# Two Fourier layers with group norm on Trainium2: the statistics of layer 1's input, cut into fewer and larger pieces

## The chip, the cores and the metric

The kernel runs on the 8 cores of one Trainium2 chip. The batch holds eight images; each core computes one image by itself, and the weights are the same for all. The metric is the device time in microseconds of the slowest core. The profile is that of one execution, on core 6, which was the slowest in it.

## The reference, cut to what matters

Each image `x` has 256 x 256 points and 64 channels. Two layers follow each other. Each normalises its input over groups of two channels (the mean and variance of a group run over all 65,536 points), sends the result through a Fourier convolution that keeps 16 x 16 modes (32 x 16 in layer 0), adds a product of the normalised input with a 64 x 64 matrix, and adds the sum to its input; layer 0 takes a silu first.

```python
def _gn(v, G=32, eps=1e-5):
    B_, H_, W_, C_ = v.shape
    g = v.reshape(B_, H_, W_, G, C_ // G)
    m = jnp.mean(g, axis=(1, 2, 4), keepdims=True)
    s = jnp.var(g, axis=(1, 2, 4), keepdims=True)
    return ((g - m) / jnp.sqrt(s + eps)).reshape(v.shape)
x = x + _L0_conv_ref(_gn(x), ...)     # silu(Fourier part + x @ W_res + b_res)
x = x + _L1_conv_ref(_gn(x), ...)     # Fourier part + x @ skip_kernel + skip_bias
```

The change concerns the mean `m` and the variance `s` of the second `_gn`, whose input is the output of layer 0.

## The kernel before, in words

**Stages.** The kernel runs through five blocks, one after the other, and a block's engines begin when those of the block before are done: `first_pass` (reads the image, its statistics, its transform), `mixing(0)` (finishes the norm, multiplies modes with weights), `layer0_pass` (writes layer 0's output back over its input, and already takes the statistics and the transform of it), `mixing(1)`, and `layer1_pass` (the output). The norm is not applied to the image: its mean and scale enter in `mixing`, on the modes and the skip matrix. So `mixing(1)` needs the statistics that `layer0_pass` gathers.

**Tiles and chunks.** The image lies in eight tiles of 32 columns; `MSTEPS` is 8. A tile holds 128 rows in the partitions, two blocks of rows (`HB` is 2), 32 columns and 64 channels. `layer0_pass` works in 64 chunks of 128 x 512 numbers (`NCH`), eight to a tile, the first four of a tile being its first block of rows. For each chunk TensorE makes the sum of the skip product and the inverse transform, ScalarE applies silu (L1065), and GpSimd adds the result to the input in place (L1099, semaphore `x1_ready`, which counts chunks). TensorE then transforms each complete tile (`dft_h`), turns the result, and ends with `dft_w`.

**Statistics.** VectorE follows behind GpSimd. For each tile, or for one block of rows of it, and each of 32 groups of channels, one `bn_stats` instruction (`bn`, L227) leaves six numbers in an entry of `bst`: count, mean and sum of squared deviations, for the even and the odd elements. `WHOLE` is the number of tiles that are taken whole; each tile behind them is taken in two entries, one for each block of rows. `BN_AT` says at which step of the pass which 4 or 8 of the 32 instructions are issued; the order on VectorE is the order of these steps. With the first group of an entry VectorE waits until GpSimd has added all chunks that the entry covers (`wait_x1`).

**Summing up.** When the entry of number `WHOLE - 1` is done, VectorE runs `row_stats` at once, over `WHOLE` entries: the mean of their means (L245, L246), one subtraction for each entry (L249), squares and sums of squares (L253, L254, L256). When all entries are done it runs `last_stats` over the entries that remain, which joins both parts (L272 to L289; the overall mean by row, `joined`, is there after L275). Then `norm_by_dve` forms the squares by row (L319 to L322), which TensorE sums over the partitions.

**TensorE's order at the end.** Behind `dft_w` (kind "w" in the list of steps, L201) TensorE's queue holds, in this order: a wait for `joined` and the product that sums the means over the partitions (`norm_means_by_pe`, L347); the first half of `combine` (L219); a wait for the squares by row and their product (`norm_squares_by_pe`, L352); the second half of `combine`; and a wait for `mr` and the product of the shift (`norm_shift_by_pe`, L357). Then the block ends.

**Loads.** All DMAs are issued by SyncE. Of those in this pass only the load of the eighth tile waits for the statistics, and only for the first entry (`bn_done` at 1), since that tile takes the place of the first. The weights of layer 1 wait for counts of TensorE.

The functions that the change touches, with the line numbers of the profile:

Of the kernel before, what the change touches and what calls it, by code (L numbers as in the profile page):

```python
# [38 lines left out]
MSTEPS = W // MW  # L39
# [98 lines left out]
def program(nc, x, xt, W0, b0, fw, conv, W1, b1, tab_d, tab_f32, tab_g, tab_join0, tab_join1, tab_r, out):  # L138
# [4 lines left out]
    with ctx:  # L143
# [90 lines left out]
        def row_stats(v, bst, sem, steps, points):  # L234

            count = [0]

            def link(ins):
                count[0] += 1
                ins.then_inc(sem, 1)  # L240
                v.wait_ge(sem, count[0])
            parts = bst[:, 0:steps].rearrange("p t g (u s) -> p t g u s", u=2)
            mean, m2 = parts[:, :, :, :, 1], parts[:, :, :, :, 2]
            mp = mean_p[:, :]
            link(nc.vector.tensor_reduce(mp, mean.rearrange("p t g u -> p g t u"), AX.XY, ALU.add))  # L245
            link(nc.vector.tensor_scalar(mp, mp, 1.0 / (2 * steps), None, ALU.mult))  # L246

            for t in range(steps):
                last = nc.vector.tensor_tensor(  # L249
                    mean[:, t], mean[:, t], mp.rearrange("p (g u) -> p g u", u=1).to_broadcast([P, G, 2]), ALU.subtract)  # L250
            link(last)
            flat_mean, flat_m2 = (a.rearrange("p t g u -> p (t g) u") for a in (mean, m2))
            link(nc.vector.tensor_tensor(flat_mean, flat_mean, flat_mean, ALU.mult))  # L253
            link(nc.vector.scalar_tensor_tensor(out=flat_m2, in0=flat_mean, scalar=float(points), in1=flat_m2,  # L254
                                                op0=ALU.mult, op1=ALU.add))
            link(nc.vector.tensor_reduce(m2_p[:, :], m2.rearrange("p t g u -> p g t u"), AX.XY, ALU.add))  # L256
            assert count[0] == ROW_LINKS
# [614 lines left out]
        def layer0_pass(S16):  # L872
# [3 lines left out]
            with ExitStack() as c:  # L876
# [7 lines left out]
                    return [c.enter_context(nc.psum_tensor(f"{name}{j}_1", [P, CH], F32)) for j in range(count)]  # L884

                BR, BF, AHEAD = 4, 2, 4
                WHOLE = MSTEPS - 3
                ENTRIES = WHOLE + (MSTEPS - WHOLE) * HB
                AHEAD1_AT = (38, 44, NCH, NCH + 1, NCH + 2, NCH + 3)
                bst = sb("bst", [P, ENTRIES, G, 6])  # L890
# [42 lines left out]
                for i in range(SCH // 2):  # L933
                    for st in range(3, WHOLE):
                        BN_AT[SCH * (st + 1) + (4 if st == 3 else 2) + i] = (st, (0, HB), st, 8 * i, 8 * i + 8)
                    for e in range(ENTRIES - WHOLE):
                        BN_AT[SCH * WHOLE + 6 + SCH // 2 * e + i] = (WHOLE + e // HB, (e % HB, e % HB + 1), WHOLE + e, 8 * i, 8 * i + 8)
                STEPS = range(-S_EARLY, NCH + 13)
# [163 lines left out]
                def _(v):  # L1102
                    for t in STEPS:
# [5 lines left out]
                        if t in BN_AT:  # L1109
# [5 lines left out]
                            if g1 == G:  # L1115
                                last.then_inc(bn_done, 1)
                                if entry == WHOLE - 1:
                                    v.wait_ge(bn_done, WHOLE)
                                    row_stats(v, bst, link, WHOLE, HB * MW)
# [188 lines left out]
        with ExitStack() as c:  # L1308
            S16 = c.enter_context(nc.sbuf_tensor("S16_1", [P, 2, W // 2, C], F16))

            S16_half = [S16[:, half].rearrange("p w c -> p (w c)").bitcast(F32) for half in range(2)]
            ahead1 = [part for place in (S16_half[0], xts_flat, S16_half[1]) for part in parts_of(place, 2, PART_WEIGHTS[1])]
            layer0_pass(S16)
            mixing(1, ahead1, ahead1_in)
# [34 lines left out]
```

## Time and profile before

| what | value |
|---|---|
| time, median of 3 runs | 388.59 us (383.94, 388.59 and 389.32) |
| the profiled execution: time, and span of its slowest core | 384.54 us, 382.7 us |
| spans of the eight cores | 376.9 to 382.7 us |
| busy: TensorE (PE), VectorE (DVE) | 307.0 us (80%), 263.6 us (69%) |
| busy: ScalarE (ACT), GpSimd (POOL) | 204.5 us (53%), 89.8 us (23%) |
| VectorE's `bn_stats` of layer 1's statistics | 352 instructions, 57.4 us |

Busy shares are means over the whole span, and the five blocks have different limits. What a change in `layer0_pass` does is read from the engines' lists of instructions in that stretch, which ends at about 256 us of the span. In these lists an entry is a start, a duration, the engine, the line, the operation, the tiles written and read, the shapes and a count of like instructions; where an idle time stands in brackets, the name behind it is what ended it. VectorE's instructions overlap a little, so a group of 32 takes less than 32 times the duration of one.

### The profile page before, as it was taken

The numbers are of one execution on the slowest core, as the hardware profiler recorded it, in microseconds if no ns is written. First come the engines' busy times: TensorE is split into PE (matmuls) and PEld (weight loads), VectorE is DVE, ScalarE is ACT, GpSimd is POOL, SyncE is SP. The second block draws the span as 40 slices with busy tenths as digits, with TensorE's granted clock in tenths as the row PEclk, the third lists the DMA queues.
The fourth block names the chain that finished last, engine by engine and source line by source line (L and its number), as shares of the span: only waits on it lengthen the run. The fifth ranks groups of instructions, "written<-read, shape, count | busy, mean of one in ns | idle before, by whom it ended". The sixth has DMA issues, their size and how long they took to land. (4 is left out here: it accounts for less than half of the span.)

```text
span 382.7 us, 6866 instructions; the slowest of 8 cores (376.9 to 382.7 us)
## 1 busy us (share of the span) xinstructions
PE 307.0 (80%) x2484; PEld 208.2 (54%) x2484; DVE 263.6 (69%) x834; ACT 204.5 (53%) x354; POOL 89.8 (23%) x86
## 2 busy tenths in 40 slices
PE   0678665829657889989899999549379999999995
PEld 0123322615323869768688776224177777777772
DVE  0098499766103822577894998876598999987783
ACT  1013312442206636777656455534668899877773
POOL 0000000021000237776787789200020000000000
PEclk9989999967886559999999999978859999999998
DMA  7997999999999715796957854806000865255547
GB/s 206 296 344 250 299 319 343 343 338 381 306 328 329 250 55 166 218 278 213 321 184 259 271 187 125 320 3 230 2 0 2 285 265 221 111 221 219 221 183 258
DMA packets 15094, 87.52 MB, mean 229 GB/s; under 512 B 1908, under 2 KB 2516, under 8 KB 7892
## 3 DMA queue, kind: packets, MB, share of 16 engines
q1 hardware_dynamic: 15060, 87.08, 67.3%
q8 instruction: 20, 0.33, 0.4%
q14 instruction: 14, 0.11, 0.1%
HBM read 68.20 MB, written 18.87 MB: 228 GB/s over the span
## 5 line engine op out<-in xcount | busy, mean ns | idle before, releaser
L1099 POOL TENSOR_TENSOR tiles<-tiles,act_out 128x512 f32<-128x512 f32 x64 | 80.4, 1272 | 33.0 <-ACT act_out L1065 32.5
L992 PE MATMUL Rp<-Wskip,xts 128*128 128x128 f32 x512 | 73.9, 291 | 5.0 <-DMA xts<-in_xt 2.9
L992 PEld LDWEIGHTS Rp<-Wskip,xts 128*128 128x128 f32 x512 | 70.8, 204 | 11.0 <-ACT act_out L1065 5.8
L227 DVE BATCH_NORM_STATS2 bst<-tiles 128x6 f32<-128x64 f32 (+1 forms) x352 | 57.4, 242 | 8.6 <-POOL tiles L1099 8.6
L227 DVE BATCH_NORM_STATS2 rows<-tiles 128x6 f32<-128x256 f32 x128 | 42.2, 410 | 26.5 <-DMA tiles<-in_x 26.5
L1065 ACT ACTIVATE act_out<-Rp,itau 128x512 f32<-128x512 f32 x64 | 43.6, 684 | 21.9 <-PE Rp L1004 21.0
L180 PE MATMUL Yp<-tiles,tab 128*64 128x512 f32 x128 | 33.7, 675 | 26.0 <-DMA Rt<-in_tab_r 13.0
L580 DVE TENSOR_TENSOR S<-Sp,Sh 99x512 f16<-99x512 f32 (+1 forms) x56 | 38.2, 681 | 23.8 <-ACT Sh L573 23.5
L1269 DVE SCALAR_TENSOR_TENSOR Tl<-Tp,q,Th 128x512 f16<-128x512 f32 x64 | 47.3, 742 | 9.2 <-ACT Th L1239 9.1
L1239 ACT ACTIVATE Th<-Tp,q 128x512 f16<-128x512 f32 x64 | 43.7, 684 | 12.6 <-PE Tp L1202 11.9
L573 ACT ACTIVATE Sh<-Sp,tab 99x512 f16<-99x512 f32 (+1 forms) x56 | 38.1, 684 | 11.1 <-PE Sp L565 9.1
L1202 PE MATMUL Tp<-tab,tiles 128*128 128x128 f32 x256 | 39.8, 281 | 0.1
L180 PEld LDWEIGHTS Yp<-tiles,tab 128*64 128x64 f32 x128 | 9.5, 154 | 48.7 <-DMA tiles<-in_x 18.8
L467 ACT ACTIVATE xts<-Yp 128x512 f32<-128x512 f32 x16 | 9.6, 597 | 49.0 <-PE Yp L180 49.0
L1202 PEld LDWEIGHTS Tp<-tab,tiles 128*128 128x128 f32 x256 | 31.1, 145 | 3.8 <-DVE Tl L1269 0.5
L565 PE MATMUL Sp<-D,rows 96*99 96x64 f16 (+3 forms) x320 | 26.8, 225 | 6.5 <-DVE rows L546 6.5
L565 PEld LDWEIGHTS Sp<-D,rows 96*99 96x99 f16 (+1 forms) x320 | 25.4, 141 | 9.8 <-DVE rows L546 7.3
L768 ACT ACTIVATE rows<-Ob_m 128x512 bf16<-128x512 f32 x16 | 10.0, 627 | 37.5 <-DVE Ob_m L642 37.2
L642 DVE TENSOR_TENSOR Ob_m<-Op_m,tab 128x512 f32<-128x512 f32 x16 | 10.9, 690 | 25.0 <-PE Op_m L834 24.9
L1004 PE MATMUL Rp<-S,G 99*128 99x512 f16 x64 | 25.1, 399 | 1.5 <-DVE S L580 1.5
L1218 PE MATMUL Rp<-G,S 93*128 93x256 f16 x128 | 24.6, 273 | 0.0
L1214 PE MATMUL Rp<-Th,Whi 128*128 128x512 f16 x64 | 24.3, 380 | 0.1
(180 smaller groups left out, 387.2 us busy)
## 6 DMA issues: line engine op xcount, KB each, us to landing
tiles<-in_x SPq DMA_DIRECT2D x11, 2048.0 KB, 19.2
xts<-in_xt SPq DMA_DIRECT2D x32, 512.0 KB, 5.3
out<-xts SPq DMA_DIRECT2D x10, 1024.0 KB, 4.0
tiles<-in_fw SPq DMA_DIRECT2D x4, 2048.0 KB, 19.1
more_weights_ahead<-in_fw SPq DMA_DIRECT2D x3, 2048.0 KB, 33.9
S<-in_conv SPq DMA_DIRECT2D x6, 1024.0 KB, 7.3
out<-rows SPq DMA_DIRECT2D x4, 1024.0 KB, 4.0
xts<-in_fw SPq DMA_DIRECT2D x1, 2048.0 KB, 15.2
```

Of the source, the lines that this page charges most:

```text
L180: last = nc.tensor.matmul(bank[rows * t:rows * t + rows, :], Fh[:, hb, 0:rows], tile[:, hb].rearrange("p (w c) -> p w c", c=C)[:, wide * j ...
L227: return nc.vector.bn_stats(bst[:, st, g, :], tiles.rearrange("p t b (w c) -> p (t b w) c", c=C)[:, :, 2 * g:2 * g + 2])
L565: last = nc.tensor.matmul(bank[0:K3, width * u:width * u + width], Q16[:, o0 + u].rearrange("p a k -> p (a k)"), D16[:, P * half + w0:P * ...
L573: return nc.scalar.activation(Sh[0:K3, n % 2, :].rearrange("p (w o) -> p w o", o=o), bank[0:K3, :].rearrange("p (o w) -> p w o", o=o), ACT ...
L580: return nc.vector.tensor_tensor(S16[0:K3, half, w0:w0 + width, o0:o0 + o], bank[0:K3, :].rearrange("p (o w) -> p w o", o=o), Sh[0:K3, n % ...
L992: last = nc.tensor.matmul(Rp[ch % BR][:, P * i:P * i + P], xts[:, u % XT, P * wp:P * wp + P], Wskip[:, :], start=i == 0, stop=False)
L1004: nc.tensor.matmul(Rp[t % BR][:, :], G16[0:K3, P * hb:P * hb + P], S16[0:K3, t // HC, w0:w0 + 8, :].rearrange("p w c -> p (w c)"), start=F ...
L1065: nc.scalar.activation(act_out[:, ch % AO, :], Rp[ch % BR][:, :], ACT.Silu, scale=itau[:, 0:1])\
L1099: nc.gpsimd.tensor_tensor(chunk(ch), chunk(ch), act_out[:, ch % AO, :], ALU.add).then_inc(x1_ready, 1)
L1202: last = nc.tensor.transpose(Tp[t % BT][:, P * i:P * i + P], tiles[:, SLOT1[st], hb, P * wp:P * wp + P], ident)
L1239: nc.scalar.activation(Th[:, t % NT, :], Tp[t % BT][:, :], ACT.Copy, scale=q[:, 0:1]).then_inc(th_ready, 1)
L1269: nc.vector.scalar_tensor_tensor(out=Tl[:, t % NT, :], in0=Tp[t % BT][:, :], scalar=q[:, 0:1], in1=Th[:, t % NT, :], op0=ALU.mult, op1=ALU ...
```

## The change

`WHOLE` grows from five to seven tiles: the sixth and the seventh tile are taken in one entry each instead of two, and only the eighth in two. `bst` then has 9 entries instead of 11. `row_stats` runs behind the seventh tile instead of the fifth and sums seven entries; `last_stats` sums two entries instead of six. All else follows from `WHOLE`: in `BN_AT` the sixth tile's 32 instructions stand at steps 50 to 53 and the seventh's at 58 to 61, and the eighth tile's halves stay at 62 to 65 and 66 to 69.

```diff
@@ -884,7 +884,7 @@ layer0_pass
                 BR, BF, AHEAD = 4, 2, 4
-                WHOLE = MSTEPS - 3
+                WHOLE = MSTEPS - 1
                 ENTRIES = WHOLE + (MSTEPS - WHOLE) * HB
                 AHEAD1_AT = (38, 44, NCH, NCH + 1, NCH + 2, NCH + 3)
                 bst = sb("bst", [P, ENTRIES, G, 6])
```

## Rows read from the trace of the kernel before

**Rows 1.** Instructions of VectorE in order, 206 to 246 us (start, us, engine, line, operation).

```profile
206.87 6.29 DVE L227 BATCH_NORM_STATS2 bst<-tiles 128x6 f32<-128x128 f32 x32 [5.35 <-POOL tiles L1099]
213.19 0.73 DVE L245 TENSOR_REDUCE mean_p<-bst 128x32 f32<-128x320 f32 x1
213.95 0.75 DVE L246 TENSOR_SCALAR mean_p<-mean_p 128x32 f32<-128x32 f32 x1
214.74 1.84 DVE L249 TENSOR_TENSOR bst<-bst,mean_p 128x64 f32<-128x64 f32 x5
216.61 0.62 DVE L253 TENSOR_TENSOR bst<-bst 128x320 f32<-128x320 f32 x1
...
218.54 12.24 DVE L227 BATCH_NORM_STATS2 bst<-tiles 128x6 f32<-128x64 f32 x96
231.40 4.15 DVE L227 BATCH_NORM_STATS2 bst<-tiles 128x6 f32<-128x64 f32 x32 [0.62 <-POOL tiles L1099]
...
241.71 4.17 DVE L227 BATCH_NORM_STATS2 bst<-tiles 128x6 f32<-128x64 f32 x32 [0.81 <-POOL tiles L1099]
```

**Rows 2.** Instructions of GpSimd in order, 212 to 242 us.

```profile
212.17 3.73 POOL L1099 TENSOR_TENSOR tiles<-tiles,act_out 128x512 f32<-128x512 f32 x3 [0.67 <-ACT act_out L1065]
...
228.87 6.19 POOL L1099 TENSOR_TENSOR tiles<-tiles,act_out 128x512 f32<-128x512 f32 x5 [0.89 <-ACT act_out L1065]
235.46 6.22 POOL L1099 TENSOR_TENSOR tiles<-tiles,act_out 128x512 f32<-128x512 f32 x5 [0.40 <-ACT act_out L1065]
```

**Rows 3.** Instructions of VectorE in order, 245 to 252 us.

```profile
245.91 0.81 DVE L272 TENSOR_REDUCE joined<-bst 128x32 f32<-128x384 f32 x1
...
247.31 0.98 DVE L279 TENSOR_TENSOR bst<-bst,joined 128x64 f32<-128x64 f32 x6
...
248.44 0.70 DVE L283 TENSOR_TENSOR bst<-bst 128x384 f32<-128x384 f32 x1
...
250.02 0.65 DVE L288 TENSOR_REDUCE mean_p<-bst 128x32 f32<-128x384 f32 x1
250.71 0.19 DVE L289 TENSOR_TENSOR m_p<-m_p,mean_p 128x32 f32<-128x32 f32 x1
...
251.60 0.19 DVE L322 SCALAR_TENSOR_TENSOR row_dev<-row_dev,m_p 128x32 f32<-128x32 f32 x1
```

**Rows 4.** Instructions of TensorE in order, 246 to 265 us.

```profile
246.96 1.06 PE L201 MATMUL Sp<-rows,tab 128*32 128x512 f32 x8 [0.78 <-ACT rows L1090]
...
251.85 0.41 PE L352 MATMUL Sp<-row_dev,ones 128*128 128x32 f32 x2 [1.93 <-DVE row_dev L322]
...
254.78 0.37 PE L357 MATMUL Sp<-Wd,mr 64*1 64x64 f32 x2 [1.50 <-DVE mr L336]
256.75 3.60 PE L834 MATMUL Op_m<-S,rows 128*8 128x256 f32 x32 [1.60 <-DVE rows L702]
...
262.40 1.90 PE L834 MATMUL Op_m<-S,rows 128*8 128x256 f32 x32
```

**Rows 5.** Instructions of VectorE in order, 58 to 73 us (first layer).

```profile
58.83 0.50 DVE L245 TENSOR_REDUCE mean_p<-rows 128x32 f32<-128x192 f32 x1
59.36 0.18 DVE L246 TENSOR_SCALAR mean_p<-mean_p 128x32 f32<-128x32 f32 x1
59.57 0.53 DVE L249 TENSOR_TENSOR rows<-rows,mean_p 128x64 f32<-128x64 f32 x3
60.14 0.41 DVE L253 TENSOR_TENSOR rows<-rows 128x192 f32<-128x192 f32 x1
...
72.34 0.25 DVE L272 TENSOR_REDUCE joined<-rows 128x32 f32<-128x64 f32 x1
```

**Rows 6.** VectorE's instructions of line 670 (duration ns: min/median/max).

```profile
L670 DVE TENSOR_TENSOR rows<-Xall,rs_m x4: 264/428/483, 83.9 to 87.2; 128x64 f32<-128x64 f32 x4
```

**Rows 7.** Engines by stretch (stretch, us, busy of the engines, PEclk, DMA share, GB/s).

```profile
255.00:257.00 2.00, 0.40 (x6) 0.15 (x8) 1.10 (x5) 1.02 (x2) 0.00 (x0) 0.50 0.00 0
```

**Rows 8.** TensorE's instructions of line 843 (duration ns: min/median/max).

```profile
L843 PE MATMUL Mp_m<-norm_m,ones x4: 250/312/373, 118.1 to 270.8; 128*128 128x1 f32 x4
```

## The prediction, made before the changed kernel was run

> **What bounds the kernel now.** The chain of waits reaches back only to the start of layer 1's last pass, so for the pass before it I read the instruction lists of VectorE (DVE in the rows), GpSimd (POOL) and TensorE (PE) over its last 50 us. GpSimd adds one chunk per 1.25 us in trains that stop only where ScalarE is late: the 44th to 46th add run from 212.17 to 215.90, the 55th to 59th from 228.87, the 60th to 64th from 235.46 to 241.68 [rows 2]. So the 56th add ends at about 231.35 and the 64th at 241.68. VectorE takes the statistics behind it. In rows 1 the reader is to see that it keeps pace: the sum over five tiles and three half tiles fill the time from 213.19 to 230.78, the next half starts at 231.40 after 0.62 us of idling for GpSimd, and the last at 241.71 after 0.81 us, when the last add has just ended. What follows has no gap: 4.17 us of bn_stats, then `last_stats` from 245.91 to 250.90, then the squares by row, done at 251.79 [rows 3]. TensorE, through with its transform at 248.0, idles for exactly this result (1.93 us before L352), then for `mr` (1.50 us before L357), and layer 1's mixing starts 4.96 us after the squares, at 256.75 [rows 4]. So the end of this pass is the 64th add plus VectorE's own work behind it; each microsecond there moves everything behind, and earlier VectorE time matters only once it no longer fits between the adds.
>
> **The change, part by part.** The statistics of tiles 5 and 6 (counted from 0) become 32 instructions per tile over 128 points each instead of 64 over 64. A whole tile takes 6.29 us, a half 4.15 [rows 1], so each tile saves 2 x 4.15 - 6.29 = 2.0 us of VectorE time. A whole tile must wait for its second half: tile 5 for the 48th add, tile 6 for the 56th. `row_stats` moves from behind tile 4 to behind tile 6, and takes seven entries; `last_stats` takes two entries instead of six. No DMA, and no ScalarE or GpSimd instruction, is added or moved: SyncE's load of the eighth tile waits for the first entry alone, and layer 1's weights wait for TensorE.
>
> *Until 231.4 us.* Tile 5 now starts at the 48th add and is done well before the 56th. VectorE, full until 230.78 before, idles at 213 and again ahead of the 56th add. That is free, and buys nothing: the 2.0 us saved on tile 5 and the 5.35 us that `row_stats` took there fall into waits for GpSimd.
>
> *Tile 6.* It starts where its second half starts now, at 231.40, and runs 6.29 us, to 237.72.
>
> *`row_stats` behind it, alone.* In the first layer, with GpSimd idle, its instructions took 0.50, 0.18, 0.53 (three subtractions) and 0.41 us on 192 numbers, with two more like the last [rows 5]; on 320 numbers 0.73 and 0.62 [rows 1]. Carried on to 448: 0.95 for L245, 0.18 for L246, 1.12 for seven subtractions at 0.147 us each beyond the first three, 0.81, 0.79 and 0.76 for the last three, and 0.2 for gaps: 4.8 us.
>
> *The same beside GpSimd.* Before, L246 took 0.75 us instead of 0.18 and ended with GpSimd's 45th add; the five subtractions took 1.84 instead of 0.82, the first of them held until the 46th ended at 215.90; the reduction between was in line, and what came after GpSimd fell idle too [rows 1, 2, 5]. So 1.6 us of the 5.35 were collisions. After the change `row_stats` lies at 237.72, inside the unbroken train that ends at 241.68 [rows 2]. I walk it: L245 to 238.67; L246 held to the end of the 62nd add, 239.24; the first subtraction to that of the 63rd, 240.54; the second to that of the 64th, 241.78; the other five free, to 242.55; the last three with their gaps to 245.0: 7.3 us. The lower end is 4.8 (VectorE is never held), the copied collisions of before would give 6.4, the upper end is 7.8 (all are held to the end of the train, and GpSimd is late by a little). I take 7.3 because where both engines ran queues of such operations, in layer 0's mixing, VectorE's 64-number products took a median of 428 ns, against 264 for the quickest of the four [rows 6]: the hold came back again and again.
> The Trainium skill (SBUF — State Buffer, "Who interferes with whom") says that a VectorE instruction with two SBUF inputs, or a tensor_scalar in a two-port mode, and a GpSimd one that reads SBUF shut each other out for the whole instruction, while tensor_reduce never contends. By that rule the sum is that of the walk, 7.3 rather than 6.4; the trace agrees on which of the five kinds were held.
>
> *The eighth tile.* Its halves had each started with GpSimd's 60th and 64th add, the last at 241.71 [rows 1]; both now wait behind `row_stats`: 245.0 + 2 x 4.15 + gaps = 253.35. This is the term that costs: all of `row_stats`, and the half that used to hide between the adds.
>
> *`last_stats`.* On 384 numbers its long instructions took 0.81, 0.70 (there are two like this) and 0.65, and six subtractions 0.98 [rows 3]; in the first layer a reduction took 0.25 on 64 numbers and a product 0.41 on 192 [rows 5]. On 128 that is about 0.37, twice 0.33 and 0.32, and two subtractions 0.39: 2.1 us less of 4.99, so 2.9. It ends at 256.25, against 250.90: **5.35 us later**.
>
> *TensorE's queue.* `norm_means_by_pe` waits for `joined`, and queued behind it are half of `combine`, the squares' product, the other half and the shift's product. Before, `joined` was there when TensorE came; now it comes at about 254.4, and TensorE idles from 248.0. The product and the first half of `combine` still fit before the squares at 257.1. But the granted clock was already 0.50 at 255 to 257 us, after waits of 1.9 and 1.5 us [rows 7], and will be low earlier: the two products on the path (L352, L357) should run at the lower level, where a product of the same kind took 373 ns against 250 at the higher, each in two passes [rows 8]. I add 0.4 us, between 0 and 0.8.
>
> **Sum: 5.35 + 0.4 = 5.8 us slower**, with bounds of 2.8 and 6.7. The profiled execution took 384.54 us (its span is 382.7), so it would take 390.3. That execution lies at the lower of two levels that the times show (383.94 and 384.54; 388.59 and 389.32), 4 us under the median of 388.59; the middle of the four is 386.6, and I set the forecast on it: 392.4 us.
>
> **The rivals.**
> *1. No collisions.* GpSimd lets VectorE through: `row_stats` takes 4.8 us, and with 0 to 0.4 for the clock the sum is 2.8 to 3.2: 389.6. For it: only two holds are seen in the second pass. Against: both lasted to the end of an add. One hold in place of three lies between.
> *2. Faster, by the shorter tail.* The last half still starts with the 64th add, and only `last_stats` counts: 2.1 us less, 384.5. It decides on whether `row_stats` ends by 237.5, so that one half fits before 241.71. Tile 6 alone ends at 237.72, unless the 56th add came some 5 us earlier, which the trains do not give.
> *3. Slower by over 2%.* The long idling leaves TensorE at the lower clock through layer 1's mixing. Now 32 products take 3.60 us at its start and 1.90 from 262.40 on [rows 4]; two more such sets at the slow rate are 3.4 us, the joining products beside them up to 1.5: 5.8 + 4.9 = 10.7, so 397.3. Against it: the clock was 0.50 at that start before too, [rows 7], and while TensorE went on working its products came back to the faster rate by 262.40 [rows 4].
>
> **How the numbers follow.** Forecast (two or three holds) 0.63, rival 1 0.22, rival 2 0.07, rival 3 0.06, 0.02 for something else. The range: rival 1 at the lower level, 384.0 + 2.8 = 387, to the forecast's upper bound at the higher, 389.3 + 6.7 = 396. A measurement of this kernel tells about 2%, 7.8 us, from no change. Rival 3 exceeds that, and the forecast does where runs of both levels are set against each other: 0.11. Only an unforeseen case is faster by as much: 0.01. The rest, 0.88, is within.
>
> **What would show it.** Before the 56th add VectorE idles for several microseconds; tile 6 is one block of 32 instructions that starts with the 56th add; L249, seven instructions, takes about 3.3 us (1.2 without holds); GpSimd's train ends as before or a few tenths later; the last half starts some 7 us behind the last add without a gap in front; `last_stats` takes 2.9 us; TensorE idles some 6 us before L347. If the last half starts with the 64th add, the mechanism is wrong; if `row_stats` takes 5 us, the collisions are; if the mixing's later products take 3.6 us per 32, rival 3 holds.

## The result, and the profile after

The changed kernel takes 392.19 us (median), 1.0123 times the kernel before, with a 95% interval of 1.0069 to 1.0177: slower by 2.7 to 6.8 us, 4.8 in the middle. The forecast was 392.4 us, 5.8 slower.

The profiled execution took 393.39 us, its slowest core was core 5. Its list of VectorE's instructions (start, us, engine, line, operation; an idle time and what ended it in brackets):

```profile
222.28 6.28 DVE L227 BATCH_NORM_STATS2 bst<-tiles 128x6 f32<-128x128 f32 x32 [7.02 <-POOL tiles L1099]
233.49 6.28 DVE L227 BATCH_NORM_STATS2 bst<-tiles 128x6 f32<-128x128 f32 x32 [4.93 <-POOL tiles L1099]
239.80 0.97 DVE L245 TENSOR_REDUCE mean_p<-bst 128x32 f32<-128x448 f32 x1
240.81 0.52 DVE L246 TENSOR_SCALAR mean_p<-mean_p 128x32 f32<-128x32 f32 x1
241.36 3.23 DVE L249 TENSOR_TENSOR bst<-bst,mean_p 128x64 f32<-128x64 f32 x7
244.62 0.76 DVE L253 TENSOR_TENSOR bst<-bst 128x448 f32<-128x448 f32 x1
...
246.99 8.19 DVE L227 BATCH_NORM_STATS2 bst<-tiles 128x6 f32<-128x64 f32 x64
255.22 0.35 DVE L272 TENSOR_REDUCE joined<-bst 128x32 f32<-128x128 f32 x1
...
257.88 0.19 DVE L289 TENSOR_TENSOR m_p<-m_p,mean_p 128x32 f32<-128x32 f32 x1
...
258.78 0.19 DVE L322 SCALAR_TENSOR_TENSOR row_dev<-row_dev,m_p 128x32 f32<-128x32 f32 x1
```

GpSimd's list at the same place:

```profile
230.96 6.19 POOL L1099 TENSOR_TENSOR tiles<-tiles,act_out 128x512 f32<-128x512 f32 x5 [0.89 <-ACT act_out L1065]
237.55 6.22 POOL L1099 TENSOR_TENSOR tiles<-tiles,act_out 128x512 f32<-128x512 f32 x5 [0.40 <-ACT act_out L1065]
```

GpSimd's trains are those of [rows 2], 2.1 us later on this core for reasons ahead of the change's place. VectorE, which before worked without a gap from 213.19 to 230.78 [rows 1], now idles 7.02 and 4.93 us for it, and then falls behind: the sum over seven tiles lies across the last train and ends at 246.96, 3.2 us after the last add, with both halves of the eighth tile still to do. TensorE's list:

```profile
251.09 1.06 PE L201 MATMUL Sp<-rows,tab 128*32 128x512 f32 x8 [0.78 <-ACT rows L1090]
256.06 0.64 PE L347 MATMUL Sp<-joined,ones 128*128 128x32 f32 x2 [3.90 <-DVE joined L275]
...
259.03 0.64 PE L352 MATMUL Sp<-row_dev,ones 128*128 128x32 f32 x2 [0.42 <-DVE row_dev L322]
...
262.18 0.37 PE L357 MATMUL Sp<-Wd,mr 64*1 64x64 f32 x2 [0.61 <-DVE mr L336]
264.15 3.60 PE L834 MATMUL Op_m<-S,rows 128*8 128x256 f32 x32 [1.61 <-DVE rows L702]
...
269.36 1.90 PE L834 MATMUL Op_m<-S,rows 128*8 128x256 f32 x32
```

The wait for `joined` ahead of L347 is 3.90 us here. Before, on core 6, there was none:

```profile
247.95 0.41 PE L347 MATMUL Sp<-joined,ones 128*128 128x32 f32 x2
```

The mixing's first 32 products take 3.60 us and later ones 1.90, both as in [rows 4].

To compare executions whose earlier passes differ by microseconds, I cut each core's time at four events: the end of GpSimd's last add (L1099), the end of the squares by row (L322), the mixing's first product (L834), and its product of the norms (L843). On core 5 the first stretch is 258.97 - 243.77 = 15.20. Means over the eight cores, in us; the last column is the ratio of times to the kernel before, with its 95% interval. In the profile of before_filled, cores 4 to 7 ran about 1% slower than the others at a lower clock, so what is read from it below comes from cores 0 to 3:

| kernel | add to squares | squares to mixing | mixing to norms | norms to end | ratio |
|---|---|---|---|---|---|
| before | 10.12 | 5.23 | 13.93 | 112.8 | 1 |
| changed | 15.24 | 5.18 | 14.38 | 113.0 | 1.0123 (1.0069 to 1.0177) |
| early_sum | 9.40 | 5.07 | 13.40 | 113.0 | 1.0014 (0.9975 to 1.0053) |
| sum_behind_adds | 12.83 | 5.18 | 14.09 | 112.6 | 1.0072 (1.0032 to 1.0113) |
| halves_late_sum | 16.05 | 5.18 | 13.84 | 112.8 | 1.0133 (1.0076 to 1.0191) |
| six_whole | 12.16 | 5.16 | 14.43 | 113.3 | 1.0114 (1.0050 to 1.0178) |
| mean_in_psum | 13.43 | 5.18 | 13.75 | 112.8 | 1.0123 (1.0046 to 1.0201) |
| after_filled | 17.18 | 9.40 | 12.47 | 112.1 | 1.0269 (1.0204 to 1.0333) |
| before_filled | 10.10 | 8.37 | 12.95 | 113.2 | 1.0096 (1.0052 to 1.0141) |
| after_half_filled | 15.26 | 5.77 | 12.91 | 113.0 | 1.0137 (1.0087 to 1.0187) |
| before_half_filled | 10.11 | 4.86 | 12.96 | 112.7 | 0.9994 (0.9951 to 1.0036) |

In the changed kernel the first stretch is 15.20 to 15.27 us on every core, before it was 10.08 to 10.17: 5.12 us, all of the loss that stands clear of the scatter. The stretch begins where the last add ends, so it leaves out what makes the adds themselves late. From the 55th add's start to the 64th's end GpSimd takes 12.80 to 12.81 us on every core before and after the change. It takes 12.88 in halves_late_sum, but 13.25 in six_whole and 13.34 in mean_in_psum: to the first stretch of these two 0.45 and 0.53 us have to be added. The mean time of the last add itself differs by up to 2.8 us between these profiles (237.6 to 240.4 us) in no order that follows the edits, which is why the times alone tell so little of effects under 2 us.

### The profile page after: what moved, and what is told of

The parts are those of the page before. It is cut to its first block and busy times, and to the rows that moved or that the text cites. A ratio compares the mean times of both kernels' runs of the same rounds, so it can differ in the third digit from the quotient of the medians.

```text
span 391.5 us, 6800 instructions; the slowest of 8 cores (383.4 to 391.5 us)
## 1 busy us (share of the span) xinstructions
PE 313.0 (80%) x2484; PEld 211.7 (54%) x2484; DVE 259.0 (66%) x768; ACT 204.6 (52%) x354; POOL 89.7 (23%) x86
## 5 line engine op out<-in xcount | busy, mean ns | idle before, releaser
L1099 POOL TENSOR_TENSOR tiles<-tiles,act_out 128x512 f32<-128x512 f32 x64 | 80.3, 1270 | 32.6 <-ACT act_out L1065 32.1
L227 DVE BATCH_NORM_STATS2 bst<-tiles 128x6 f32<-128x128 f32 (+1 forms) x288 | 53.3, 262 | 17.3 <-POOL tiles L1099 17.3
L180 PE MATMUL Yp<-tiles,tab 128*64 128x512 f32 x128 | 34.9, 695 | 27.1 <-DMA Rt<-in_tab_r 14.0
```

Of the source, the lines that this page charges most:

```text
L180: last = nc.tensor.matmul(bank[rows * t:rows * t + rows, :], Fh[:, hb, 0:rows], tile[:, hb].rearrange("p (w c) -> p w c", c=C)[:, wide * j ...
L227: return nc.vector.bn_stats(bst[:, st, g, :], tiles.rearrange("p t b (w c) -> p (t b w) c", c=C)[:, :, 2 * g:2 * g + 2])
L1099: nc.gpsimd.tensor_tensor(chunk(ch), chunk(ch), act_out[:, ch % AO, :], ALU.add).then_inc(x1_ready, 1)
```

## The experiments

### What costs: the whole tiles, or the sum that moved?

**early_sum**, one part alone:

```diff
-                WHOLE = MSTEPS - 1
+                WHOLE, SUMMED = MSTEPS - 1, MSTEPS - 3
...
-                                if entry == WHOLE - 1:
+                                if entry == SUMMED - 1:
...
-                    last_stats(v, bst, link, WHOLE, ENTRIES - WHOLE, HB, HB * MW)
+                    last_stats(v, bst, link, SUMMED, ENTRIES - SUMMED, HB, HB * MW)
```

> Only one part of the change: tiles 5 and 6 are taken whole, but the sum beforehand stays over five tiles, behind tile 4, and the last sum takes the four entries that remain. (It weighs these four alike, so the double weight of the two whole tiles is left out.) Measured from GpSimd's last add to the end of the squares by row, where before shows 10.1 us and the changed kernel 15.2. My theory, that the moved sum is the whole loss: tile 6 ends 4.0 us ahead of the last add, two halves take 8.2, the last sum about 3.9, the squares 0.9, so 9.0; time 1 us under before. Rival, that waiting for whole tiles is the loss: 14 or more, and a time as in the changed kernel.

Four of the cores show 9.07 to 9.09 us. The other four do not (9.29 to 10.09), and VectorE's list on core 0 shows the reason:

```profile
232.40 14.47 DVE L227 BATCH_NORM_STATS2 bst<-tiles 128x6 f32<-128x128 f32 x96 [4.75 <-POOL tiles L1099]
...
250.66 0.19 DVE L289 TENSOR_TENSOR m_p<-m_p,mean_p 128x32 f32<-128x32 f32 x1
251.91 0.19 DVE L319 TENSOR_SCALAR total<-Sp 128x32 f32<-128x32 f32 x1 [1.06 <-DMA bd<-in_b]
```

The last sum is early, but the next step then waits 1.06 us for layer 1's small skip loads, which SyncE issues behind the weights; on cores 4 and 5 the same wait is 0.54 and 0.24, and on core 2 it is 0.95 for TensorE's product of the means. These are what is late next. So the whole tiles cost nothing, the rival (that waiting for them is the loss) falls, and the moved sum is the whole loss. The microsecond under before is in the stretch on half of the cores; in the times, 1.0014, it is not to be seen.

**halves_late_sum**, the other part alone, on the kernel before:

```diff
-                                if entry == WHOLE - 1:
-                                    v.wait_ge(bn_done, WHOLE)
+                                if entry == WHOLE + 3:
+                                    v.wait_ge(bn_done, WHOLE + 4)
                                     row_stats(v, bst, link, WHOLE, HB * MW)
```

> The other part alone: all tiles as before (halves for 5 and 6) and a sum beforehand over five tiles as before, but issued behind tile 6's second half instead of behind tile 4. If each instruction that GpSimd shuts out waits for one more add while the train of adds lasts: the product that scales the mean and four of the five subtractions are held, the sum ends 2.3 us behind the last add, two halves take 8.2, the last sum 5.0 and the squares 0.9, so 16.4 us; time 6 us over before and 1 over the changed kernel, though the sum is shorter. Rival, holds are a constant of some 1.6 us: 13.4. Without holds: 11.8.

Measured: 16.05 us on the mean, 16.03 to 16.06 on each core. VectorE, then GpSimd, on core 7:

```profile
235.80 0.73 DVE L245 TENSOR_REDUCE mean_p<-bst 128x32 f32<-128x320 f32 x1
236.57 0.43 DVE L246 TENSOR_SCALAR mean_p<-mean_p 128x32 f32<-128x32 f32 x1
237.03 5.05 DVE L249 TENSOR_TENSOR bst<-bst,mean_p 128x64 f32<-128x64 f32 x5
242.11 0.60 DVE L253 TENSOR_TENSOR bst<-bst 128x320 f32<-128x320 f32 x1
```

```profile
235.68 6.30 POOL L1099 TENSOR_TENSOR tiles<-tiles,act_out 128x512 f32<-128x512 f32 x5 [0.40 <-ACT act_out L1065]
```

Five subtractions, 0.82 us alone by the prediction's estimate, take 5.05, to the end of the train at 241.98. One by one they took 1.26, 1.33, 0.23, 1.29 and 1.31 us: four were held, each until an add had ended, and the third slipped through between two adds. It is the same on all eight cores, and it is what the expectation said. So the hold comes back while the train lasts, as the prediction's walk assumed, and a constant of 1.6 us falls. The sum over five tiles takes 8.2 us in this place, more than the 7.2 us of the changed kernel's sum over seven a little later, for it meets more of the train. It ends 2.0 us behind the last add, against 3.2 there; the stretch is the longer one all the same, since `last_stats` still has six entries to sum.

### What the holds cost, and what is held

A hold is here the time by which an instruction of VectorE or GpSimd takes longer beside the other engine than alone; a train is a run of adds without a pause.

**sum_behind_adds**:

```diff
-                                if entry == WHOLE - 1:
-                                    v.wait_ge(bn_done, WHOLE)
+                                if entry == WHOLE:
+                                    v.wait_ge(bn_done, WHOLE + 1)
                                     row_stats(v, bst, link, WHOLE, HB * MW)
```

> The changed kernel with the sum over seven tiles moved behind the first half of the eighth tile, where GpSimd has finished its adds; VectorE's instructions are the same, in another order. My theory, that 2.4 us of the sum are holds by GpSimd's adds: the sum takes 4.8 us instead of 7.2, and the squares end 12.8 us behind the last add instead of 15.2; time 2.4 us under the changed kernel and 2.7 over before. Rival, that the sum takes so long by itself: 15.2 as in the changed kernel.

12.83 us, 2.41 less than in the changed kernel. VectorE on core 1:

```profile
241.92 0.97 DVE L245 TENSOR_REDUCE mean_p<-bst 128x32 f32<-128x448 f32 x1
242.92 0.18 DVE L246 TENSOR_SCALAR mean_p<-mean_p 128x32 f32<-128x32 f32 x1
243.13 1.14 DVE L249 TENSOR_TENSOR bst<-bst,mean_p 128x64 f32<-128x64 f32 x7
244.30 0.79 DVE L253 TENSOR_TENSOR bst<-bst 128x448 f32<-128x448 f32 x1
```

The same instructions, alone: 0.18 for 0.52 and 1.14 for 3.23, while the reduction took 0.97 in both places. Holds are 2.4 of the 5.1 us; the other 2.7 are plain VectorE work that no longer fits between the adds, with what the shorter `last_stats` saves already taken off.

**mean_in_psum**:

```diff
-            mp = mean_p[:, :]
-            link(nc.vector.tensor_reduce(mp, mean.rearrange("p t g u -> p g t u"), AX.XY, ALU.add))
-            link(nc.vector.tensor_scalar(mp, mp, 1.0 / (2 * steps), None, ALU.mult))
+            mp = mean_at[:, :]          # columns 256 to 287 of Nbank, in PSUM
+            link(nc.vector.tensor_reduce(mean_p[:, :], mean.rearrange("p t g u -> p g t u"), AX.XY, ALU.add))
+            link(nc.vector.tensor_scalar(mp, mean_p[:, :], 1.0 / (2 * steps), None, ALU.mult))
+            nc.vector.tensor_copy(mean_p[:, :], mp)
```

> The changed kernel, with the mean of the seven tiles kept in PSUM while the sum beforehand runs, so that the seven subtractions read one input from SBUF and one from PSUM (a copy back to SBUF is added, 0.2 us). The later products still read two inputs from SBUF. If it is the second SBUF input that is held: the scaling takes about 0.2 us instead of 0.52 and the seven subtractions 1.2 instead of 3.2; the first long product then starts before the adds end and is itself held, so that the sum ends 1 to 2 us sooner. Rival, that any short instruction beside GpSimd is held, or that the subtractions are slow by themselves: 3.2 us as in the changed kernel.

VectorE on core 6 (lines 251, 255 and 256 are the changed kernel's 249, 253 and 254), then GpSimd:

```profile
240.61 0.19 DVE L246 TENSOR_SCALAR Sp<-mean_p 128x32 f32<-128x32 f32 x1
...
240.95 1.11 DVE L251 TENSOR_TENSOR bst<-bst,Sp 128x64 f32<-128x64 f32 x7
242.09 0.88 DVE L255 TENSOR_TENSOR bst<-bst 128x448 f32<-128x448 f32 x1
243.01 1.71 DVE L256 SCALAR_TENSOR_TENSOR bst<-bst 128x448 f32<-128x448 f32 x1
```

```profile
237.36 6.74 POOL L1101 TENSOR_TENSOR tiles<-tiles,act_out 128x512 f32<-128x512 f32 x5 [0.39 <-ACT act_out L1067]
```

With one input in PSUM the seven subtractions run beside the same train in 1.11 us, not 3.23; the product that writes to PSUM is free too. Of the two long products behind them, with both inputs in SBUF, the first is hardly held (0.88 for 0.76) and the second is (1.71 for 0.76), and the train grows from 6.22 to 6.74 us: the hold works both ways. The Trainium skill (SBUF — State Buffer, "Who interferes with whom") says of a VectorE instruction with at most one SBUF input, outside the two-port modes, that it does not contend with GpSimd; this trace agrees. The stretch is 13.43 us, 1.8 less than in the changed kernel; with the 0.53 us by which the last add itself is later, some 1.3 are left, and the time does not resolve them.

**six_whole**, half of the change (`WHOLE = MSTEPS - 2`):

> Half of the change: six tiles whole, the sum behind tile 5, tile 6 and 7 in halves. The sum starts 15.2 us ahead of the last add, across a gap between two trains of adds. If its two long products are each held by an add: the sum ends 7.9 us ahead of the last add, four halves take 16.6, the last sum 3.9, the squares 0.9: 13.4 us, 3.3 us over before. If only the short instructions are held, the four halves keep pace with the adds and it is 10 to 10.5, no slower than before.

12.16 us, between the two theories. VectorE, then GpSimd, on core 6:

```profile
227.81 0.99 DVE L249 TENSOR_TENSOR bst<-bst,mean_p 128x64 f32<-128x64 f32 x6
228.83 1.64 DVE L253 TENSOR_TENSOR bst<-bst 128x384 f32<-128x384 f32 x1
230.50 1.66 DVE L254 SCALAR_TENSOR_TENSOR bst<-bst 128x384 f32<-128x384 f32 x1
```

```profile
228.63 13.27 POOL L1099 TENSOR_TENSOR tiles<-tiles,act_out 128x512 f32<-128x512 f32 x10 [0.90 <-ACT act_out L1065]
```

The subtractions fell into GpSimd's pause and were free; both long products were held, for most of an add each, not for a whole one as I had it. GpSimd's two last trains became one of 13.27 us without a pause, where before the two and the pause took 12.81. With that, half of the change costs 2.5 us: 2.04 in the stretch and 0.45 ahead of it.

### The clock term, and products of no use

**after_filled** and **before_filled** put products of no use into TensorE's waits, so that it does not idle there:

```diff
+        def filler(bank, n):
+            for _ in range(n):
+                nc.tensor.matmul(bank[0:ROWS, :], Fh[:, 0, 0:ROWS], tiles[:, SLOT0[MSTEPS - 1], 0, 0:CH], start=True, stop=True)
...
+                                filler(Rp[0], 9)        # before_filled: 0
                                 pe.wait_ge(link, JOINED)
...
                                     combine(bank, Zsb, 1, (0, 1))
+                                    filler(Rp[1], 3)    # before_filled: 2
...
+                    filler(Rp[2], 3)
                     pe.wait_ge(skip_in, SKIP_LOADS)
```

> The changed kernel, with products of no use put into TensorE's waits: nine ahead of its wait for the mean by row, three ahead of each of the waits for the squares and the shift, two at the start of layer 1's mixing. This is for the clock term of the sum. My theory: the granted clock stays at 1.00, the products of the means, squares and shift take 0.41 us instead of 0.64, from the squares to the mixing it is 4.9 instead of 5.2, and the mixing's first 32 products take 1.9 us instead of 3.6, of which at most 1.7 come through, less what then waits for weights. Rival: the clock is low there whatever TensorE does, and all stays as in the changed kernel; or the mixing is bound by its last two weight loads, and the time does not move.

> The kernel before the change with such products in the same places (none ahead of the mean by row, two, three and two). If the clock can be held up: from the squares to the mixing 4.9 us on every core, the mixing's first 32 products 1.9 us instead of 3.6, and 1 to 1.7 us less time than before. If the clock is low whatever TensorE does, or the mixing waits for its weights: no change, or up to 0.4 us more where a product of no use stands in the way.

Both missed their theory because the products were too long. TensorE in after_filled, on core 0 (line 209 is the filler, 840 the mixing's products):

```profile
249.51 9.31 PE L209 MATMUL Rp<-tiles,tab 128*64 128x512 f32 x18
...
260.01 2.74 PE L209 MATMUL Rp<-tiles,tab 128*64 128x512 f32 x6
...
269.57 1.91 PE L840 MATMUL Op_m<-S,rows 128*8 128x256 f32 x32
```

Each filler, two entries in the count, took 0.91 us at the higher clock (2.74 for three, granted clock 1.00), twice what I had counted on, and with two more at the start of the mixing they ran past the end of the waits: from the squares to the mixing it is 4.2 us more in after_filled, and 2.6 in before_filled (7.83 for 5.20, cores 0 to 3 of both). But the mixing's first products took 1.91 us for 3.60, at a granted clock of 1.00 for 0.50, and the stretch to the norms was 12.47 us, not 14.38, and on those four cores 12.39, not 13.62: the low clock is not there whatever TensorE does. early_sum shows the same without fillers: on its cores 1, 3 and 7 the first products took 1.91 us, and on core 3 the granted clock was 1.00 all the way from 248 to 262 us. So both ran again with 256 columns in place of 512, and with fewer of them (five, two, three and one).

> The changed kernel with half-size products of no use in TensorE's waits: five ahead of its wait for the mean by row, two and three ahead of those for the squares and the shift, one at the start of layer 1's mixing. The full-size ones took 0.91 us each and overran the waits; these should take 0.46 and fit. My theory: nothing is delayed, the squares still end 15.2 us behind the last add, from there to the mixing it is 4.85 us instead of 5.18, so that the clock term of my sum is 0.3; from the mixing's start to its product of the norms 12.5 us instead of 14.4. Rival: with less work in the waits the clock falls all the same, and these stay 5.18 and 14.4.

> The kernel before the change with half-size products in the same places (none ahead of the mean by row, two, three and one). My theory: the squares end 10.1 us behind the last add, from there to the mixing 4.85 us on the cores whose clock was not low already, and from the mixing's start to its product of the norms 12.5 us instead of 13.9: 1 to 1.5 us less time than before, the first version to beat it. Rival: the clock falls all the same, or the weights' last load sets the end of the mixing: no change.

In before_half_filled nothing is delayed (10.11 us, and 4.85 to 4.87 on every core), and TensorE on core 4 shows the faster mixing:

```profile
250.47 0.41 PE L356 MATMUL Sp<-row_dev,ones 128*128 128x32 f32 x2
...
255.28 1.91 PE L840 MATMUL Op_m<-S,rows 128*8 128x256 f32 x32
```

From the last add to the norms it takes 27.93 us against 29.28: 1.35 us less. Of this 0.37 lies ahead of the mixing, mostly because cores 2 and 5 of the kernel before were already late there (6.14 and 6.25 us), at the lower clock ahead of the place of the fillers; that is not their doing. The other 0.97 is in the mixing, less than the 1.7 that the first products save: on core 4 TensorE then waits 1.21 us for VectorE. Its time, 0.9994 times that of before (0.9951 to 1.0036), shows none of it, so that it beats the kernel before is not shown. In after_half_filled three cores reach 4.85 us, so the clock term there is 5.18 - 4.85 = 0.33. On the five others TensorE had run out of fillers and idled 2.7 to 2.9 us ahead of L347 (at most 0.2 on the three); the clock was low when the later fillers came, and they stood in the way (5.59 to 6.82).

## Why the prediction was right, and where it was not

The mechanism was right where the loss lies; two steps behind it were not. Step by step, on the profile of core 5:

- **Tile 6** starts when the 56th add has ended and takes 6.28 us, for 6.29 forecast; what the two tiles save is idled away ahead of it (7.02 and 4.93 us).
- **`row_stats` beside GpSimd**: 7.2 us for 7.3, L246 0.52 for 0.54, the seven subtractions 3.23 for 3.3. The choice of the walk over the copied collisions (6.4 us) is borne out by halves_late_sum; sum_behind_adds prices the holds at 2.4 us and the sum alone at 4.8, the lower end of the forecast.
- **The eighth tile**: its halves follow without a gap in 8.19 us, for 8.35. **`last_stats`** takes 2.85, for 2.9.
- **Together** 5.1 us for 5.35, the same on every core.
- **The clock term was mis-sized**, and one of its two products was misread. From the squares to the mixing it is 5.18 us on every core after the change, and was 4.84 to 4.95 on six cores before: 0.2 to 0.3 us for 0.4. L352 did slow down (0.41 to 0.64 us), but L357 takes 0.37 both times: the 0.37 in [rows 4] was already at the lower clock (granted 0.50; on core 0, at 1.00, it took 0.27).
- **TensorE's first free moment** was read from one core. It was to idle some 6 us before L347; it idled 3.2 to 5.1. The turning products ahead of it (L189) took 3.5 to 3.8 us on the seven other cores before the change, and on all eight after it; the 2.6 us on core 6, the profiled one, were the exception. There 1.93 us of idling preceded L352 [rows 4], on five cores 0.8 to 1.05, and on cores 2 and 5 none. On these two TensorE came about 1 us behind VectorE, so that the end of the pass was not VectorE's work alone; there the change moved the mixing's start by 4.0 and 4.2 us only.
- The **mixing** took 0.45 us longer to the norms (14.38 for 13.93), with a longer wait for its last weights. I forecast nothing there. The mean of the first 32 products accounts for 0.14 us of it: 3.60 on all cores after, 2.89 to 3.44 on three cores before. The other kernels without fillers scatter from 13.40 to 14.43 without order, so whether the change has a part in the rest stays open.

On six cores the terms add to some 5.4 us for 5.8 forecast. Over all eight the mixing starts 5.07 us later behind the last add (20.42 for 15.35), and the times say 4.8, between 2.7 and 6.8. That the measured 392.19 lies 0.2 us beside the forecast 392.4 is in part luck: the medians on record are 3.6 us apart, and the base of 386.6 was the middle of four times. The two levels that these four seemed to show are not there: of 53 later times of the kernel before, 50 lie between 383.2 and 389.4 without a gap. Rival 1 falls with the subtractions' 3.23 us, rival 2 since the last half began 7.3 us after the last add, rival 3 since the later products ran at the faster rate in both kernels.

## What to carry to other kernels

Work that is cheaper in sum can be dearer where it stands: the sum beforehand was hidden as long as it was done before the last adds, and whatever of it lies behind the last releasing event is paid in full. Before moving VectorE work, lay it against GpSimd's list: count which instructions read two inputs from SBUF or, like L246 (0.52 us for 0.18), scale from SBUF to SBUF, and how many adds are left in the train. Moving one of the two inputs to PSUM, or the instructions to where GpSimd pauses, removed their holds here, but what then met the train was held in their place, and delayed the adds. With the sum out of the way altogether, as in early_sum, the next late thing shows itself (here small loads queued behind large ones).

## What the runs showed that I had not expected

GpSimd pays for the meeting as well as VectorE: its train took 6.74 us instead of 6.22 when long products of VectorE got in between. Beside the short subtractions of halves_late_sum, four of which were held, it took only 6.30. And the granted clock was at its lower level not only in the waits. On core 5 of the changed kernel the engines by stretch (PE, PEld, DVE, ACT and POOL busy, granted clock, DMA share, GB/s) show 0.50 while TensorE was at work on the last tile for 2.44 of 3 us:

```profile
246.00:249.00 3.00, 2.44 (x11) 2.23 (x12) 2.93 (x18) 1.47 (x3) 0.00 (x0) 0.50 1.01 429
```
